# Biases of the last stage summed in the banks by TensorE, silu and product read from the banks

## The chip, the cores and the metric

One Trainium2 chip; the kernel runs on 8 cores, each with the same program on its own 16 time steps of all 16 batches (256 rows of 256 channels, as two row tiles of 128). The metric is the device time of one execution, in microseconds, of the slowest core; lower is better. The cores exchange nothing.

## The reference

Eight gated residual layers over x (16 batches, 128 steps, 256 channels): four attention-like layers and four feed-forward ones. The change concerns the last one, a feed-forward layer in 8-bit activations and ternary weights, hidden width 1024:

```python
def bit_linear(x, w, b):
    gamma_x = jnp.clip(jnp.max(jnp.abs(x), axis=-1, keepdims=True), 1e-05, None)
    scale_x = 127.0 / gamma_x
    x_dq = jnp.clip(jnp.round(x * scale_x), -128.0, 127.0) / scale_x
    ...
    gamma_w = jnp.clip(jnp.mean(jnp.abs(w)), 1e-05, None)
    w_dq = jnp.clip(jnp.round(w / gamma_w), -1.0, 1.0) * gamma_w
    ...
    return jnp.einsum('bsd,hd->bsh', x_ste, w_ste) + b
gate = jax.nn.silu(bit_linear(x, gate_w, gate_b))
val = bit_linear(x, val_w, val_b)
return bit_linear(gate * val, out_w, out_b)
...
x = x + jnp.tanh(g_ffn[3]) * _L3_ffn_ref(_layernorm(x, axis=-1), ...)
```

## The kernel before

The program is a chain of stages, each a block in which every engine has its own hand-written instruction list; at a block's end all engines meet, and the next block starts at 237.2 us for the last one. Within a block, order comes from the lists and from semaphores alone. The stages that matter are channel attention (`channel_attention_phase`), the SwiGLU layer (`gated_phase` with `routed` false), causal attention (`causal_attention_phase`) and the last stage (`bit_phase`). `keep_busy(count)` issues 2 x count small bf16 products that compute nothing; they stand where TensorE would be idle.

In `bit_phase` the row tiles are r = 0, 1 (each 128 rows) and the hidden width is cut into halves i = 0, 1 of 512. VectorE normalises both tiles (L128), takes their peaks (L2064), one size and one reciprocal for both (L2067, L2068), rounds by adding a large constant (L2070) and converts to bf16 queries (L2074). TensorE, behind 76 fillers (L2208), transposes the queries (L2213), ScalarE copies them (L2168), and TensorE makes gate and value of each (r, i) with two products of 512 columns each (L2222), in four banks. VectorE turns each gate bank into scale x bank + bias (L2082, `gate`), ScalarE does silu of that (L2177) and scales the value bank (L2174), and GpSimd adds the value bias (L2198). The product gate x value (L2041) is on VectorE for three of the four (r, i) and on GpSimd for the last. Then per row tile: peaks of each half (L2091), size (L2096, L2100), inverse (L2104), rounding (L2109, both halves on VectorE), conversion (L2113); TensorE transposes (L2231), ScalarE copies (L2182), TensorE multiplies by the output weights (L2240), VectorE adds scale x bank to a base (L2121), and SP stores. The base is x + gated output bias, made by GpSimd at the stage's start (L2190, L2194). 92 more fillers (L2225) stand between gate/value and the transposes.

The two hidden biases are loaded in the causal stage as full 128-row tiles (L1786 to L1788), and the same stage has GpSimd make the block queries of 7 of 8 groups (L1794). In the SwiGLU stage GpSimd only computes the norm's power (L121). The mean weight sizes `g.gw` and their inverses `g.gw_inv` exist since the channel-attention stage.

## Time and profile before

| | us |
|---|---|
| median of 3 runs (lowest, highest) | 264.53 (263.46, 265.20) |
| the profiled execution | 264.37 |
| its span on the slowest core, core 0 | 262.5 |
| spans of the other cores | 260.1 to 261.7 |
| busy in the span: TensorE, VectorE, ScalarE, GpSimd | 219.2, 168.4, 133.7, 109.8 |

The span runs from the first to the last instruction of a core; what is left to the execution's time lies around it. A share of busy time is an average over very different stages, so a stage is read by what its engines wait for.

### The profile page before, as it was taken

Reading aid. Unit: us, or ns where it says so; the run is one execution under the profiler, and the core shown is the slowest. Engines: PE = TensorE matmul, PEld = TensorE weight load, DVE = VectorE, ACT = ScalarE, POOL = GpSimd, SP = SyncE. Lnnn points to the kernel's source line nnn. Section 1 sums busy time; section 2 is a strip of 40 time slices with the busy share of each in tenths; the row PEclk is TensorE's granted clock in tenths of the full one; section 3 lists DMA queues with packets and bytes.
Section 4 is the critical chain, followed back from the end, with each engine's and each line's share of the span. In section 5 each row is a group of like instructions: output and inputs, shape, how many; then the busy total and the mean of one; then the engine's idle time right before and its main releaser. Section 6 shows DMA issues by size and latency. Waiting matters only on the chain. (4 is left out here: it accounts for less than half of the span.)

```text
span 262.5 us, 6610 instructions; the slowest of 8 cores (260.1 to 262.5 us)
## 1 busy us (share of the span) xinstructions
PE 219.2 (83%) x2654; PEld 189.7 (72%) x2655; DVE 168.4 (64%) x397; ACT 133.7 (51%) x278; POOL 109.8 (42%) x115
## 2 busy tenths in 40 slices
PE   0058999899899979999998988877799789997962
PEld 0034589887789979999988865545599768886651
DVE  0699587555635677455547868869616555667893
ACT  1477470397144376466425066677645247832711
POOL 1386201396710199788701099500100178004640
PEclk9999999999999999999999999999999999999999
DMA  5999999996230035640003800000000140000001
GB/s 104 293 356 327 330 320 328 353 257 194 104 124 0 2 84 165 233 120 2 0 2 103 304 1 4 2 0 2 0 2 0 26 157 4 2 2 2 0 2 40
DMA packets 9293, 28.57 MB, mean 109 GB/s; under 512 B 1390, under 2 KB 2542, under 8 KB 8240
## 3 DMA queue, kind: packets, MB, share of 16 engines
q1 hardware_dynamic: 9024, 27.33, 32.5%
q0 software_dynamic: 240, 0.83, 1.1%
q8 instruction: 21, 0.34, 0.5%
q14 instruction: 8, 0.07, 0.1%
HBM read 27.90 MB, written 0.26 MB: 107 GB/s over the span
## 5 line engine op out<-in xcount | busy, mean ns | idle before, releaser
L1227 POOL TENSOR_TENSOR experts_low<-ahead_moe_raw,experts_high 128x768 fp32r<-128x768 f32 x18 | 34.9, 1949 | 21.3 <-ACT experts_high L1195 21.3
L163 PE MATMUL wkv_ps_free<-all_ones_bf 128*128 128x128 bf16 x304 | 21.1, 234 | 13.7 <-POOL wkv_shift L446 13.7
L163 PEld LDWEIGHTS wkv_ps_free<-all_ones_bf 128*128 128x128 bf16 x304 | 19.5, 105 | 16.6 <-issue 15.3
L1499 DVE TENSOR_REDUCE ca_neg_max<-ca_ps_m 128x2 fp32r<-128x512 f32 x32 | 20.5, 685 | 3.4 <-PE ca_ps_m L1619 3.4
L1573 ACT ACTIVATE ca_prob<-ca_ps_s 128x512 f32<-128x512 f32 x32 | 16.5, 603 | 9.0 <-PE ca_ps_s L1640 8.3
L1268 DVE TENSOR_TENSOR moe_hid_l<-moe_hid,moe_hid_h 128x512 fp32r<-128x512 f32 x13 | 13.8, 1062 | 8.9 <-ACT moe_hid_h L1218 8.9
L867 POOL TENSOR_TENSOR experts_low<-ahead_moe_raw,experts_high 128x768 fp32r<-128x768 f32 x8 | 16.3, 2060 | 1.2 <-DVE ret_yn L824 1.0
L1234 DVE TENSOR_TENSOR moe_silu<-moe_silu,moe_ps_u 128x512 f32<-128x512 f32 x13 | 8.9, 687 | 11.2 <-ACT moe_silu L1201 11.2
L1328 PE MATMUL moe_ps_y<-experts_high,moe_hid_h 128*128 128x256 f32 x52 | 14.8, 285 | 0.6 <-DVE moe_hid_l L1268 0.6
L1307 PE MATMUL moe_ps_g<-experts_xh,experts_high 128*128 128x256 f32 x52 | 14.2, 294 | 1.3 <-POOL experts_low L1227 1.3
L1195 ACT CAST experts_high<-ahead_moe_raw 128x768 fp32r<-128x768 f32 x18 | 14.9, 829 | 0.4 <-PE moe_ps_y L1328 0.4
L1218 ACT CAST moe_hid_h<-moe_hid 128x512 fp32r<-128x512 f32 x13 | 8.1, 620 | 13.6 <-DVE moe_hid L1255 13.6
L1328 PE MATMUL moe_ps_y<-experts_low,moe_hid_h 128*128 128x256 f32 x52 | 14.7, 283 | 0.0
L1328 PE MATMUL moe_ps_y<-experts_high,moe_hid_l 128*128 128x256 f32 x52 | 14.7, 283 | 0.0
L1887 ACT ACTIVATE causal_prob<-causal_ps_s,causal_neg 128x128 f32<-128x128 f32 x32 | 11.3, 369 | 6.5 <-DVE causal_neg L1819 6.4
L1307 PE MATMUL moe_ps_g<-experts_xh,experts_low 128*128 128x256 f32 x52 | 13.6, 283 | 0.0
L1307 PE MATMUL moe_ps_u<-experts_xh,experts_low 128*128 128x256 f32 x52 | 13.6, 283 | 0.0
L1307 PE MATMUL moe_ps_u<-experts_xh,experts_high 128*128 128x256 f32 x52 | 13.6, 283 | 0.0
L1201 ACT ACTIVATE moe_silu<-moe_ps_g 128x512 f32<-128x512 f32 x13 | 7.8, 597 | 10.3 <-PE moe_ps_u L1307 10.3
L1640 PE MATMUL ca_ps_s<-ca_qs_max,all_kst 32*128 32x256 f32 x64 | 7.9, 324 | 5.4 <-ACT ca_prob L1573 5.4
L1307 PEld LDWEIGHTS moe_ps_g<-experts_xh,experts_high 128*128 128x128 f32 x52 | 9.9, 191 | 1.9 <-issue 1.0
L1794 POOL TENSOR_TENSOR causal_qbd<-causal_qt,all_causal_hmask 128x128 f32<-128x128 f32 x28 | 10.5, 410 | 2.1 <-ACT causal_qt L1871 2.1
(372 smaller groups left out, 667.8 us busy)
## 6 DMA issues: line engine op xcount, KB each, us to landing
ahead_moe_raw<-in_moe_w SPq DMA_DIRECT2D x13, 768.0 KB, 4.7
swi_w_swi_raw<-in_swi_w SPq DMA_DIRECT2D x1, 2304.0 KB, 9.5
wkv_xs<-in_x_all SPq DMA_DIRECT2D x4, 512.0 KB, 9.0
all_v<-in_ctx SPq DMA_DIRECT2D x2, 1024.0 KB, 13.6
all_vt<-in_ctx_t SPq DMA_DIRECT2D x1, 2048.0 KB, 24.6
all_bit_wq<-in_ca_k SPq DMA_DIRECT2D x1, 1024.0 KB, 18.1
ahead_ret_pack<-in_ret_pack SPq DMA_DIRECT2D x1, 1024.0 KB, 21.0
all_bit_raw<-in_bit_gate_w SPq DMA_DIRECT2D x1, 1024.0 KB, 23.6
```

Of the source, the lines that this page charges most:

```text
L163: nc.tensor.matmul(bank[:, 0:P], g.ones_bf[:], g.ones_bf[:], start=True, stop=True)
L867: nc.gpsimd.tensor_tensor(g.low[:, t % RING], g.moe_raw[:, t % RAW], g.high[:, t % RING], ALU.subtract).then_inc(w_low, 1)
L1195: nc.scalar.copy(g.high[:, t % ring], g.moe_raw[:, t % RAW]).then_inc(high_ready, 1)
L1227: nc.gpsimd.tensor_tensor(g.low[:, t % ring], g.moe_raw[:, t % RAW], g.high[:, t % ring], ALU.subtract).then_inc(low_ready, 1)
L1234: nc.vector.tensor_tensor(silu[:, p % 2], silu[:, p % 2], ps_u[p % 2][:], ALU.mult).then_inc(prod_ready, 1)
L1268: nc.vector.tensor_tensor(hid_l[:, p % 2], hid[:, p % 2], hid_h[:, p % 2], ALU.subtract).then_inc(hid_l_ready, 1)
L1307: ins = nc.tensor.matmul(dst[:, cols], wt[:, t % ring, at], xt[:, h], start=(m == 0), stop=(m == 3 * CH - 1))
L1328: ins = nc.tensor.matmul(ps_y[:, r], ht[:, p % 2, at], wt[:, t % ring, 2 * C:3 * C], start=(t == 0 and m == 0 and r == 0), stop=(t == tile ...
L1499: nc.vector.tensor_reduce(neg_max[:, u % 2, :, m, MAXROW:MAXROW + 1], ps_m[(NBLK * u + m) % 3][:], AX.X, ALU.max, negate=True).then_inc(ma ...
L1573: nc.scalar.activation(prob[:, u % 3, m], ps_s[e % 3][:], ACT.Exp).then_inc(s_taken, 1)
L1794: ins = eng.tensor_tensor(qbd[:, b, h], qt[:, h, b].rearrange("p (o t) -> p o t", o=1).to_broadcast([P, HH, TO]), hmask[:].rearrange("p (i ...
L1887: nc.scalar.activation(prob[:, n % 2, i], ps_s[n % 2][:, i], ACT.Exp, bias=neg[:, u:u + 1], accum_out=total[:, u:u + 1]).then_inc(prob_rea ...
```

## The change

Both hidden biases are divided by the weight size, split by GpSimd into a high and a low part in fp32r (`split_bias`: the gate's in the SwiGLU stage, the value's in the causal stage, where the output bias is gated too), and kept on 64 rows, of which four are not zero. In `bit_phase` the inverse of each row's activation size is turned from a column into a row: ScalarE scales the identity by it, TensorE multiplies 64 rows of ones with that diagonal, ScalarE copies the bank as the high part and VectorE subtracts for the low part. A third product of 64 rows by 512 columns then adds the bias into each gate and value bank. ScalarE's silu reads the gate bank with the scale, and VectorE's product reads the value bank with its scale; `gate`, the value scaling, GpSimd's additions and its product are gone. The queries are made for row tile 0 completely before row tile 1. The rounding of each second half goes to ScalarE. The base waits for the queries. Fillers: 60 and 12 for 76, 8 for 92, and 16 new ones after row tile 0's output. The bias loads move to the channel-attention stage. Declarations are left out below.

```diff
+def scale_bias(nc, pool, g):
+
+    pool.wait_ge(g.bias_loaded, 16 * 2)
+    for n in range(2):
+        for m in range(2):
+            nc.gpsimd.tensor_scalar(g.bias_scale[:, n, m:m + 1], g.gw_inv[0:2 * ROW, n:n + 1],
+                                    g.bias_raw[:, 2 * HID + m:2 * HID + m + 1], None, ALU.mult).then_inc(g.bias_scaled, 1)
+    pool.wait_ge(g.bias_scaled, 4)
+
+
+def split_bias(nc, pool, g, n):
+
+    raw = g.bias_raw[:, n * HID:(n + 1) * HID]
+    nc.gpsimd.tensor_scalar(g.bias_high[:], raw, g.bias_scale[:, n, 0:1], None, ALU.mult).then_inc(g.bias_parts, 1)
+    nc.gpsimd.tensor_scalar(g.bias_low[:], raw, g.bias_scale[:, n, 1:2], None, ALU.mult).then_inc(g.bias_parts, 1)
+    pool.wait_ge(g.bias_parts, 2 * (n + 1))
+    nc.gpsimd.tensor_tensor(g.bias_rows[:, n], g.bias_high[:], g.bias_low[:], ALU.add).then_inc(g.bias_split, 1)
+    pool.wait_ge(g.bias_split, n + 1)
...
             source.norm.on_gpsimd(nc, pool, g)
-            if routed:
+            if not routed:
+                scale_bias(nc, pool, g)
+                split_bias(nc, pool, g, 0)
+            else:
...
+            sp.dma_start(g.bias_raw[:], a["bit_bias"]).then_inc(g.bias_loaded, 16)
+            sp.dma_start(g.out_bias[:], a["bit_out_b"]).then_inc(g.bias_loaded, 16)
...
-        @block.sync
-        def _(sp):
-            for n, name in enumerate(("bit_gate_b", "bit_val_b")):
-                sp.dma_start(g.bias[n][:], a[name]).then_inc(g.bias_loaded, 16)
-            sp.dma_start(g.out_bias[:], a["bit_out_b"]).then_inc(g.bias_loaded, 16)
...
+            pool.wait_ge(g.bias_loaded, 16 * 2)
+            nc.gpsimd.tensor_scalar(g.gated_bias[:], g.out_bias[:], g.gates[:, 7:8], None, ALU.mult).then_inc(
+                g.bias_gated, 1)
+            split_bias(nc, pool, g, 1)
+            pool.wait_ge(g.bias_gated, 1)
...
+            def normed(r):
+                one = slice(r, r + 1)
+                step(norm.apply(nc, xn[:, r], g.x, r))
+                step(nc.vector.tensor_reduce(peak[:, one], xn[:, r], AX.X, ALU.max, apply_absolute_value=True))
+
+            def queries(r):
+
+                one = slice(r, r + 1)
+                step(nc.vector.tensor_scalar(size[:, one], peak[:, one], 1e-5, 1.0 / 127.0, ALU.max, ALU.mult))
+                nc.vector.reciprocal(inv[:, one], size[:, one]).then_inc(sizes_inverted, 1)
+                dve.wait_ge(sizes_inverted, r + 1)
+                step(nc.vector.tensor_scalar(rnd[:, r], xn[:, r], inv[:, one], MAGIC_ROUND, ALU.mult, ALU.add))
+                nc.vector.tensor_scalar(qx[:, r], rnd[:, r], MAGIC_ROUND, 127.0, ALU.subtract, ALU.min).then_inc(
+                    q_ready, 1)
+                nc.vector.tensor_scalar(scale[:, r], g.gw[:, 0:2], size[:, one], None, ALU.mult).then_inc(
+                    scale_ready, 1)
...
+            def low_rows(r):
+
+                dve.wait_ge(inv_high, r + 1)
+                low = (slice(ROW, 2 * ROW), slice(r * P, (r + 1) * P))
+                nc.vector.tensor_tensor(inv_rows[low], ps_inv[low], inv_rows[low], ALU.subtract).then_inc(inv_low, 1)
 
             def product(r, i):
+                dve.wait_ge(val_made, 2 * r + i + 1)
                 dve.wait_ge(silu_ready, 2 * r + i + 1)
-                dve.wait_ge(val_ready, 2 * r + i + 1)
-                step.on(gate_times_value(nc.vector, r, i))
+                nc.vector.scalar_tensor_tensor(hid[:, r, half(i)], ps_v[i][:], scale[:, r, 1:2], act_g[:, r, half(i)],
+                                               ALU.mult, ALU.mult).then_inc(product_ready, 1)
...
 
+                dve.wait_ge(inverse_ready, r + 1)
+                step(nc.vector.tensor_scalar(hid[:, r, half(0)], hid[:, r, half(0)], inv_h[:, r:r + 1], MAGIC_ROUND,
+                                             ALU.mult, ALU.add))
                 for i in range(2):
-                    step.on(nc.vector.tensor_scalar(hid[:, r, half(i)], hid[:, r, half(i)], inv_h[:, r:r + 1],
-                                                    MAGIC_ROUND, ALU.mult, ALU.add))
-                for i in range(2):
-                    after(step.n - 1 + i)
+                    if i:
+                        dve.wait_ge(rounded_by_act, r + 1)
                     nc.vector.tensor_scalar(qh[:, r, half(i)], hid[:, r, half(i)], MAGIC_ROUND, 127.0, ALU.subtract,
                                             ALU.min).then_inc(h_ready, 1)
...
-            inputs()
+            normed(0)
+            queries(0)
+            normed(1)
+            low_rows(0)
+            queries(1)
             dve.wait_ge(scale_ready, NT)
-            dve.wait_ge(g.bias_loaded, 16 * 3)
-            for r in range(NT):
-                for i in range(2):
-                    gate(r, i)
+            low_rows(1)
             product(0, 0)
-            after(step.n)
             half_peak(0, 0)
             product(0, 1)
             after(step.n)
             after(step.n)
             step_size(0)
             sized = step.n
-
             product(1, 0)
             after(sized)
             inverse(0)
-            after(step.n)
+            half_peak(1, 0)
             rounded(0)
-            half_peak(1, 0)
-            dve.wait_ge(last_hid_ready, 1)
-            half_peak(1, 1)
+            product(1, 1)
             after(step.n - 1)
             guarded(1)
+            half_peak(1, 1)
             after(step.n)
             step_size(1)
             after(step.n)
             inverse(1)
-            after(step.n)
             rounded(1)
             after(step.n)
...
-            for r in range(NT):
+
+            def inverse_rows(r):
+                act.wait_ge(sizes_inverted, r + 1)
+                nc.scalar.activation(diag[:, r], g.ident[:], ACT.Identity, scale=inv[:, r:r + 1]).then_inc(diag_ready, 1)
+                act.wait_ge(inv_made, r + 1)
+                cols = slice(r * P, (r + 1) * P)
+                nc.scalar.copy(inv_rows[:, cols], ps_inv[:, cols]).then_inc(inv_high, 1)
+
+            def queries_turned(r):
                 act.wait_ge(qt_made, r + 1)
                 nc.scalar.copy(qxt[:, r].rearrange("p h t -> p (h t)"), ps_q[:, r, 0:C]).then_inc(qt_ready, 1)
+
+            def silu_of(r, i):
+                act.wait_ge(gate_made, 2 * r + i + 1)
+                nc.scalar.activation(act_g[:, r, half(i)], ps_g[i][:], ACT.Silu, scale=scale[:, r, 0:1]).then_inc(
+                    silu_ready, 1)
+
+            inverse_rows(0)
+            queries_turned(0)
+            inverse_rows(1)
+            act.wait_ge(scale_ready, 1)
+            silu_of(0, 0)
+            queries_turned(1)
+            silu_of(0, 1)
             act.wait_ge(scale_ready, NT)
+            silu_of(1, 0)
+            silu_of(1, 1)
+
+            def second_half_rounded(r):
+                act.wait_ge(inverse_ready, r + 1)
+                nc.scalar.activation(hid[:, r, half(1)], hid[:, r, half(1)], ACT.Identity, bias=plus_magic[:],
+                                     scale=inv_h[:, r:r + 1]).then_inc(rounded_by_act, 1)
+
+            act.wait_ge(magic_ready, 1)
             for r in range(NT):
-                for i in range(2):
-                    n = 2 * r + i
-                    act.wait_ge(val_made, n + 1)
-                    nc.scalar.activation(val[:, r, half(i)], ps_v[i][:], ACT.Identity, scale=scale[:, r, 1:2]).then_inc(
-                        val_scaled, 1)
-                    act.wait_ge(pre_ready, n + 1)
-                    nc.scalar.activation(act_g[:, r, half(i)], pre[:, r, half(i)], ACT.Silu).then_inc(silu_ready, 1)
-            for r in range(NT):
+                second_half_rounded(r)
...
+            nc.gpsimd.memset(plus_magic[:], MAGIC_ROUND).then_inc(magic_ready, 1)
             norm.on_gpsimd(nc, pool, g)
-            pool.wait_ge(g.bias_loaded, 16 * 3)
-
-            nc.gpsimd.tensor_scalar(gated_bias[:], g.out_bias[:], g.gates[:, 7:8], None, ALU.mult).then_inc(
-                bias_gated, 1)
-            pool.wait_ge(bias_gated, 1)
+            pool.wait_ge(q_ready, NT)
             for r in range(NT):
-                nc.gpsimd.tensor_tensor(base[:, r], g.x[:, r], gated_bias[:], ALU.add).then_inc(base_ready, 1)
-            for r in range(NT):
-                for i in range(2):
-                    pool.wait_ge(val_scaled, 2 * r + i + 1)
-                    nc.gpsimd.tensor_tensor(val[:, r, half(i)], val[:, r, half(i)], g.bias[1][:, half(i)],
-                                            ALU.add).then_inc(val_ready, 1)
-            pool.wait_ge(silu_ready, 2 * NT)
-            pool.wait_ge(val_ready, 2 * NT)
-            gate_times_value(nc.gpsimd, NT - 1, 1).then_inc(last_hid_ready, 1)
+                nc.gpsimd.tensor_tensor(base[:, r], g.x[:, r], g.gated_bias[:], ALU.add).then_inc(base_ready, 1)
...
-            keep_busy(nc, g, ps_y[:, 0:C], 38)
-            for r in range(NT):
+
+            def turn_queries(r):
+                wait(pe, inv_low, r)
+                pe.wait_ge(diag_ready, r + 1)
+                nc.tensor.matmul(ps_inv[:, r * P:(r + 1) * P], g.ones[:, 0:2 * ROW], diag[:, r], start=True,
+                                 stop=True).then_inc(inv_made, 1)
                 pe.wait_ge(q_ready, r + 1)
                 wait(pe, qt_ready, r)
                 for h in range(CH):
...
-            for r in range(NT):
-                pe.wait_ge(qt_ready, r + 1)
-                for i in range(2):
-                    for bank, w, made, read in ((ps_g[i], gate_w, gate_made, pre_ready),
-                                                (ps_v[i], val_w, val_made, val_scaled)):
-                        wait(pe, read, 2 * (r - 1) + i + 1)
-                        for h in range(CH):
-                            ins = nc.tensor.matmul(bank[:], qxt[:, r, h], w[:, h, half(i)], start=(h == 0),
-                                                   stop=(h == CH - 1))
-                        ins.then_inc(made, 1)
-            keep_busy(nc, g, ps_y[:, 0:C], 46)
+
+            def gate_and_value(r, i):
+                both = ((ps_g[i], gate_w, gate_made, silu_ready), (ps_v[i], val_w, val_made, product_ready))
+                for bank, w, made, read in both:
+                    wait(pe, read, 2 * (r - 1) + i + 1)
+                    for h in range(CH):
+                        nc.tensor.matmul(bank[:], qxt[:, r, h], w[:, h, half(i)], start=(h == 0), stop=False)
+                for n, (bank, w, made, read) in enumerate(both):
+                    pe.wait_ge(inv_low, r + 1)
+                    nc.tensor.matmul(bank[:], inv_rows[:, r * P:(r + 1) * P], g.bias_rows[:, n, half(i)], start=False,
+                                     stop=True).then_inc(made, 1)
+
+            keep_busy(nc, g, ps_y[:, 0:C], 30)
+            turn_queries(0)
+            keep_busy(nc, g, ps_t_fill, 6)
+            pe.wait_ge(qt_ready, 1)
+            gate_and_value(0, 0)
+            turn_queries(1)
+            gate_and_value(0, 1)
+            pe.wait_ge(qt_ready, NT)
+            gate_and_value(1, 0)
+            gate_and_value(1, 1)
+            keep_busy(nc, g, ps_y[:, 0:C], 4)
 
...
+                if r < NT - 1:
+                    keep_busy(nc, g, ps_g[0], 8)
...
-    a["bit_gate_b"] = rows(w["L3_ffn_gate_b"])
-    a["bit_val_b"] = rows(w["L3_ffn_val_b"])
+    bias_rows = np.zeros((2 * ROW, 2 * HID + 2), np.float32)
+    for block in (0, ROW):
+        bias_rows[block:block + 2, 0:HID] = np.asarray(w["L3_ffn_gate_b"])
+        bias_rows[block:block + 2, HID:2 * HID] = np.asarray(w["L3_ffn_val_b"])
+        bias_rows[block:block + 2, 2 * HID:] = [[1.0, 0.0], [-1.0, 1.0]]
+    a["bit_bias"] = bias_rows
```

## Rows read from the trace of the kernel before

**Rows 1.** Windows of core 0; columns: stretch, length, busy time of each engine, clock, DMA.
```profile
247.00:257.38 10.38, 6.97 (x108) 5.98 (x104) 10.14 (x24) 2.81 (x6) 5.47 (x4) 1.00 0.01 2
257.38:262.49 5.11, 1.50 (x15) 0.85 (x12) 1.15 (x3) 1.07 (x2) 0.00 (x0) 1.00 0.15 51
```

**Rows 2.** Timeline of the last stage's opening: start, duration, engine, operation, [idle before].
```profile
237.20 4.26 PEld L163 LDWEIGHTS bit_ps_y<-all_ones_bf 128*128 128x128 bf16 x76 [0.84 <-issue]
...
237.91 0.69 POOL L121 TENSOR_TENSOR bit_rstd<-bit_var,all_minus_half 128x2 f32<-128x2 f32 x1 [15.83 <-DVE bit_var L111]
...
238.64 1.04 DVE L128 TENSOR_SCALAR bit_xn<-all_x,bit_mean_var,bit_rstd 128x256 f32<-128x256 f32 x2 [0.88 <-POOL bit_rstd L121]
239.60 0.73 DVE L2064 TENSOR_REDUCE bit_peak<-bit_xn 128x1 f32<-128x256 f32 x2
239.61 1.41 POOL L2194 TENSOR_TENSOR bit_base<-all_x,bit_gated_bias 128x256 f32<-128x256 f32 x2
240.36 0.69 DVE L2067 TENSOR_SCALAR bit_size<-bit_peak 128x2 f32<-128x2 f32 x1
241.09 0.17 DVE L2068 RECIPROCAL bit_inv<-bit_size 128x2 f32<-128x2 f32 x1
241.29 0.61 DVE L2070 TENSOR_SCALAR bit_rnd<-bit_xn,bit_inv 128x256 f32<-128x256 f32 x2
241.82 0.49 DVE L2074 TENSOR_SCALAR bit_qx<-bit_rnd 128x256 bf16<-128x256 f32 x2
...
242.48 0.37 ACT L2168 COPY bit_qxt<-bit_ps_q 128x256 bf16<-128x256 bf16 x1 [3.80 <-PE bit_ps_q L2213]
```

**Rows 3.** Timeline of VectorE where the SwiGLU stage normalises.
```profile
189.69 0.74 DVE L128 TENSOR_SCALAR swi_in_xn<-all_x,swi_in_mean_var,swi_in_rstd 128x256 f32<-128x256 f32 x2 [0.88 <-POOL swi_in_rstd L121]
```

**Rows 4.** Operations on the hidden tile, last stage: count, duration ns min/median/max, starts.
```profile
L2091 DVE TENSOR_REDUCE bit_peaks_h<-bit_hid x4: 669/672/686, 248.1 to 254.7; 128x1 f32<-128x512 f32 x4
L2109 DVE TENSOR_SCALAR bit_hid<-bit_hid,bit_inv_h x4: 473/485/1294, 251.6 to 256.2; 128x512 f32<-128x512 f32 x4
L2113 DVE TENSOR_SCALAR bit_qh<-bit_hid x4: 414/418/421, 253.2 to 257.0; 128x512 bf16<-128x512 f32 x4
L2041 DVE TENSOR_TENSOR bit_hid<-bit_act_g,bit_val x3: 677/1046/1066, 247.0 to 250.8; 128x512 f32<-128x512 f32 x3
```

**Rows 5.** Timeline of TensorE, the f32 product with causal_blocks.
```profile
230.88 0.39 PE L1942 MATMUL causal_ps_f<-causal_placed,all_causal_blocks 128*128 128x128 f32 x2
```

**Rows 6.** Line 1831, causal stage: count, duration ns min/median/max, starts.
```profile
L1831 DVE TENSOR_TENSOR causal_placed<-causal_rec,all_causal_slots x8: 291/292/593, 216.1 to 232.1; 128x128 f32<-128x128 f32 x8
```

**Rows 7.** Timeline of the last stage, gate, value and last conversions.
```profile
243.54 0.59 PE L2222 MATMUL bit_ps_v<-all_bit_wq,bit_qxt 128*128 128x512 bf16 x2
...
243.85 3.23 DVE L2082 SCALAR_TENSOR_TENSOR bit_pre<-bit_ps_g,bit_scale,bias_bias 128x512 f32<-128x512 f32 x4 [1.27 <-PE bit_ps_g L2222]
...
244.24 0.69 ACT L2174 ACTIVATE bit_val<-bit_ps_v,bit_scale 128x512 f32<-128x512 f32 x1 [0.56 <-PE bit_ps_v L2222]
...
256.62 0.76 DVE L2113 TENSOR_SCALAR bit_qh<-bit_hid 128x512 bf16<-128x512 f32 x2
```

**Rows 8.** Windows of core 0, the SwiGLU stage.
```profile
188.20:208.00 19.80, 18.30 (x182) 17.50 (x182) 8.82 (x22) 8.40 (x14) 0.69 (x1) 1.00 0.00 1
```

**Rows 9.** Groups of GpSimd instructions: count, busy us, mean ns, idle before.
```profile
L1462 POOL TENSOR_TENSOR swi_w_swi_low<-swi_w_swi_raw,swi_w_swi_high 128x768 fp32r<-128x768 f32 x6 | 10.9, 1824 | 0.5
...
L2190 POOL TENSOR_SCALAR bit_gated_bias<-bias_out_bias,all_gates 128x256 f32<-128x256 f32 x1 | 0.9, 937 | 0.0
```

**Rows 10.** Timeline of VectorE in the causal stage.
```profile
227.30 0.69 DVE L1819 TENSOR_REDUCE causal_neg<-causal_ps_s 128x4 f32<-128x512 f32 x1 [1.44 <-PE causal_ps_s L1917]
...
236.20 0.43 DVE L148 BATCH_NORM_STATS2 all_stats<-all_x 128x6 f32<-128x256 f32 x1
```

**Rows 11.** Windows of core 7, its tail after the last conversion.
```profile
255.72:261.74 6.02, 2.64 (x16) 1.52 (x13) 1.15 (x3) 1.07 (x2) 0.00 (x0) 0.50 0.13 44
```

**Rows 12.** Spans and mean granted clock of the cores.
```profile
core 7: 261.7 us, clock 0.985
```

69 lines of the change are left out of this document (30 added, 39 removed).

## The prediction

> **What bounds the kernel now.** I read the page first: 262.5 us on the slowest core, inside an execution of 264.37 us (the table above has both). The diff touches one long stretch, the last stage, and puts small pieces of work into two stages before it, so I cut the span by stage next. In the last stage, which begins at 237.2, the reader should see that from 247.00 to 257.38 DVE is busy for 10.14 of 10.38 us, with TensorE and ScalarE far below [rows 1]: here VectorE's own queue sets the end. Behind it comes a tail of 5.11 us (transposes, copies, down product, one DVE operation, store) which the change leaves as it is. The opening, from the timeline [rows 2], is a dependent chain too: variance, power on GpSimd, normalise, peak, size, reciprocal, round. Neighbours on VectorE overlap by 0.08 (two conversions of 0.418 take 0.76 [rows 4, 7]), dependent ones start 0.03 to 0.035 after the end (241.09 + 0.17 to 241.29). Two rows there are too long for what they do. The 128x2 size takes 0.69 us, though a 128x2 reciprocal takes 0.17; it starts under GpSimd's second base row (239.61, 1.41 us in all) and ends with it. The two normalising operations take 1.04 us together, where the same pair in the SwiGLU stage, with GpSimd idle, takes 0.74 [rows 2, 3]. Last I read the hidden tile's own operations [rows 4]: DVE products of 1046 and 1066 ns beside a running GpSimd and 677 ns without, and a rounding of 1294 ns where its like takes 473 to 485. GpSimd beside VectorE costs VectorE time, and the change takes GpSimd out of exactly this stretch.
>
> **Opening of the last stage, new order.** The 0.10 us memset ahead of the power lies before 237.9, where GpSimd waits for the variance anyway, so it costs nothing; with that cover gone it costs 0.10. Row 0 alone: normalise 0.41 (238.64 to 239.05; half of the undisturbed 0.74 and of the overlap), peak 0.40, size and reciprocal 0.17 each, with 0.035 between dependent operations: the reciprocal is there at 239.9. Round 0.35 and convert 0.29: queries at 240.6, against 242.1 before. Row 1's normalise and peak follow, to 241.5.
> TensorE opens with 60 fillers instead of 76. Their weight loads took 4.26 us [rows 2], so 60 end at 237.20 + 3.36 = 240.56. Then the f32 product with the diagonal, 0.39 like the nearest f32 product of 128 columns [rows 5]: 241.0. ScalarE copies 64x128 (at most the 0.37 of its 256-column copy, I take 0.29): 241.3. VectorE subtracts 32x128 from the bank, 0.29 as for a 128x128 tensor-tensor (fastest 291 ns) [rows 6]: 241.7. The queries' copy ends at 241.6, four products at 0.216 each (0.216 is what the second adds to the first's 0.38 in the pair's 0.59) [rows 7] end issue at 242.5, then both bias products.
> The bias product, 64 rows of fp32r against 512 columns, has no row. Below it stands the bf16 product of the same columns, 0.216; above, an f32 product is issued as two instructions [rows 5], so 0.43. I take 0.216, since in the SwiGLU stage, where most products are fp32r of 256 columns, 182 instructions took 18.30 us, 0.10 each [rows 8]. Gate ready at 242.9, value at 243.2.
> Row 1's diagonal product must queue behind these in TensorE's order: 243.4. ScalarE, whose order is diagonal, copy, silu, reaches its first silu only after that copy (243.7), although the bank is ready at 242.9; silu 0.68 including a scale, as the 0.69 of the activation from a bank [rows 7]. First product on VectorE: 244.3, against 247.0 before. **Gain here 2.69 us.** It comes from four bank reads of 3.23 us on DVE [rows 7] that are gone, less what the two inverse rows put in.
>
> **The hidden chain on VectorE, 244.31 on.** Four products from the bank, each 0.75 like the removed scalar-tensor-tensor from a bank (3.23 for four in a row) [rows 7]: 3.00. Four peaks of 0.67 [rows 4]: 2.68. Six small operations (guard, size, inverse, per row) of 0.16: 0.96. Two roundings of 0.48 instead of four: 0.96. Four conversions of 0.42: 1.68. One scale 0.22. Sum 9.50; some ten dependent steps add 0.035 each (+0.35) and some thirteen overlaps take 0.08 each (-1.04): 8.82. Before, first product to last conversion took 257.38 - 247.00 = 10.38. **Gain here 1.56 us**, mainly the held rounding (1.29) that no longer meets GpSimd, and a second half of 0.48 twice, now on ScalarE. The price of that move: ScalarE needs 0.69 (one pointer, a bank) to 0.88 (DVE's pair, above any row of one) for it, and VectorE asks 0.86 after the inverse: 0 to 0.07 on row 1; row 0 has ScalarE to itself from 248.1.
> Is it really VectorE that is late? The second silu is ready at 245.3, VectorE asks for it at 245.7; the third at 246.65, asked at 247.3; the fourth's value bank is free early, asked at 250.0. Slack 0.4, 0.6 and over 2. So TensorE and ScalarE hide behind DVE, if a bias product is 0.216. The conversions end at 253.13. The 16 fillers after row 0's output end near 252.5, before row 1's conversion at 252.8. The tail follows at its 5.11.
>
> **Work moved ahead.** The three bias loads leave SP's queue in the causal stage and come as two at the end of SP's list in the channel-attention stage, behind all that anyone there waits for: nothing on the path, and they land some 50 us before use. If they were late, GpSimd would be late with the bias, and after it TensorE at 242.5.
> In the SwiGLU stage GpSimd was busy 0.69 of 19.80 us [rows 8]: four 64x1 multiplies and three 64x1024 operations have room. By rows: a multiply with a pointer took 0.94 for 256 columns, a subtraction 1.82 for 768 [rows 9]. A wide multiply lies between 0.94 and 3.75 (four times as wide), the addition near 2.4. So split 4.3 to 9.9 and the small four at most 3.7: over by 203.3, before 207. But the small four start just as VectorE normalises, and TensorE, busy 18.30 of 19.80 there, waits for exactly that. Price between nothing (they touch 64 elements) and the whole 0.30 (1.04 less 0.74); I take 0.30, as the only row of such a meeting shows it. The subtraction for hid_l, with two SBUF inputs, may also run slower beside the split, but TensorE is then still in its up products and asks for it later.
> GPSIMD Engine Reference (the Trainium skill), Key points, says that GpSimd shares its SBUF interfaces with VectorE and contends with 2-port operations and those with two SBUF inputs. This speaks against the change's early work; the rows at 1.04 and 0.74 agree; by the rule the sum bears the 0.30, without it 260.3 would stand.
> In the causal stage GpSimd is free from 237.91 - 15.83 = 222.08 [rows 2]. Base bias 0.94 and second split of 4.3 to 9.9 end at 227.3 to 232.9; the stage's last VectorE operation ends at 236.63 [rows 10]. Covered by 3.7 us at least; beyond it the next stage's barrier would be late one for one.
>
> **Sum.** 264.37 - 2.69 - 1.56 + 0.30 = 260.42. The profiled execution stands 0.16 below the median of 264.53, so 260.6 for the median, 1.5% faster.
>
> **Rivals.** (1) *The clock drops in the new gaps.* On core 7 the granted clock stood at 0.50 in its tail, and that tail took 6.02 us, core 0's at 1.00 took 5.11 [rows 1, 11]: 0.91 more. Before the drop TensorE had run its long fillers and then had about 1.8 us of pause and short bursts. The change leaves 8 fillers where 92 were, so the thin stretch starts 4 us earlier, with the second output still to come, and the 16 new fillers at half speed take 1.8 us in place of 0.9: with row 0's output at half speed they end some 0.8 after row 1 is converted. On the core that ends last: 260.6 + 0.9 + 0.8 = 262.3. For it: a core whose mean is 0.985 lost it there in this very execution [rows 12]. Against: the slowest core stayed at 1.00 through the same kind of pause [rows 1], and the new pause is not longer (1.6 to 1.8).
> TensorE: Matmul & The Clock Gate (the Trainium skill), What's actually happening, has the throttled state as the default which activity releases; by it this rival's 262.3 holds on cores whose thin stretch is judged idle, and core 7's 0.50 agrees.
> (2) *A bias product is two instructions.* Then 0.43 more before the first product and about 0.2 where the fourth silu meets ScalarE's first rounding: 261.2. For it: f32 does so. Against: the SwiGLU rows.
> (3) *Slower than before: GpSimd's wide operations hold VectorE in the causal stage.* The size operation was held until GpSimd's ended. If each of the three wide ones (3.75, 3.75, 2.4) held VectorE for its length, less the 1.44 that it idles before a maximum [rows 10], 9.9 - 4.3 = 5.6 would land on the path: 266.2. It decides from 3.95 us of such holding on. Against: beside the query products on GpSimd the placing took 593 ns at worst and 291 at best [rows 6], and the rest reads banks.
> (4) *The change does not shorten the chain*, because ScalarE's order (copy of row 1 before the first silu) waits for something later than I think; each us late there is a us of gain lost, and 1.4 of it bring the result within 1%: 262.0.
>
> **How the numbers follow.** Forecast 0.58 (its own range 259.8 to 261.0), clock 0.20, two instructions 0.10, late silu 0.08, slower 0.04. The low end takes the SwiGLU cost as nothing (-0.30) and 0.5 for small operations that I rounded up: 259.7. The high end takes in the clock rival, 262.3; what is left out is the slower one (0.04) and about 0.15 at the edges of the others. One per cent, about what a measurement of this kernel can tell from no change, lies at 261.9. Faster: 0.58 + 0.10 + 0.04 of the late silu + 0.06 of the clock (where it drops only on cores that end early) = 0.78; within: 0.18; slower 0.04.
>
> **What would show it.** Right: size and normalise at 0.15 and 0.41; products of 0.75 from the banks with VectorE at 95% from the first product to the last conversion, 8.8 us; that first product 7.1 us after the stage's start; bias products 0.216 apart; the SwiGLU pair near 1.0. Wrong: VectorE idle before a product with ScalarE or TensorE named (rivals 2, 4), a clock of 0.50 in the last 10 us of the slowest core (1), a causal stage over 29.2 us (3).

## The result and the profile after

| | before | after |
|---|---|---|
| median (lowest, highest), us | 264.0 (263.09, 265.20) | 261.28 (260.94, 261.45) |
| profiled execution | 264.37 | 261.15 |
| span of its slowest core | 262.5 (core 0) | 258.9 (core 7) |
| ratio with 95% interval | | 0.9893 (0.9847 to 0.9939) |

1.1% faster; the forecast was 1.5%. A second sitting of the same kernel gave 262.03 and 0.9919 (0.989 to 0.9949). Some executions of any kernel fall into a slower state, with one group of four cores at a lower clock; times and ratios here and below are those of the others. So the direction and the range held, while the size was 0.7 us off on the forecast of 260.6, and the code's part of the gain was off by more, as the stages show. Each stage is cut at its first variance, and all eight cores agree within 0.04 us (the tail excepted):

| stage, us | before | after | difference | forecast |
|---|---|---|---|---|
| SwiGLU | 19.85 | 20.35 | +0.50 | +0.30 |
| causal attention | 29.09 | 29.20 | +0.11 | 0 |
| last stage, start to first product | 9.77 | 7.63 | -2.14 | -2.69 |
| first product to last conversion | 10.38 | 8.99 | -1.39 | -1.56 |
| sum | | | -2.92 | -3.95 |

The tail behind it is 5.04 to 6.27 us, by core. The two profiled spans differ by 3.63: 3.53 less in the last stage up to its last conversion, 0.62 more in the stages ahead, 1.16 more in the tail (core 0's 5.11 against core 7's 6.27), and 1.87 less because core 7 reached the channel-attention stage that much earlier than core 0 did before. The last two are the core's lot in one execution, so what follows is argued from stage lengths.

Windows of core 7, the answer to [rows 1] and [rows 11] (same columns), with the spans of two cores behind it:

```profile
235.98:243.60 7.62, 7.62 (x90) 5.52 (x90) 4.75 (x19) 3.78 (x9) 2.23 (x4) 1.00 0.01 2
243.60:252.59 8.99, 7.78 (x49) 4.42 (x49) 8.73 (x22) 4.81 (x8) 0.00 (x0) 0.88 0.00 0
252.59:258.86 6.27, 2.65 (x25) 2.00 (x23) 1.16 (x4) 1.07 (x2) 0.00 (x0) 0.77 0.12 42
```

```profile
core 0: 257.2 us, clock 0.998
...
core 7: 258.9 us, clock 0.990
```

VectorE is busy for 8.73 of 8.99 us in the middle stretch and sets its end, apart from 0.09 us that the third product loses to its silu (below). New is that TensorE is busy in 7.78 of them, and that the clock mean is 0.88: on this core the granted clock fell to half 14.38 us into the stage, for 3.41 us. The tail of 6.27 is that fall's: cores without it need 2.42 us from the last conversion to VectorE's last operation, this one 3.63.

The opening of the last stage on core 7, the answer to [rows 2]:

```profile
235.95 3.37 PEld L163 LDWEIGHTS bit_ps_y<-all_ones_bf 128*128 128x128 bf16 x60 [0.84 <-issue]
...
237.42 0.41 DVE L128 TENSOR_SCALAR bit_xn<-all_x,bit_mean_var,bit_rstd 128x256 f32<-128x256 f32 x1 [0.91 <-POOL bit_rstd L121]
237.87 0.42 DVE L2090 TENSOR_REDUCE bit_peak<-bit_xn 128x1 f32<-128x256 f32 x1
238.32 0.15 DVE L2095 TENSOR_SCALAR bit_size<-bit_peak 128x1 f32<-128x1 f32 x1
238.50 0.16 DVE L2096 RECIPROCAL bit_inv<-bit_size 128x1 f32<-128x1 f32 x1
...
241.53 0.18 PEld L2265 LDWEIGHTS bit_ps_g<-bias_bias_rows,bit_inv_rows 64*128 64x128 f32 x1 [0.42 <-issue]
241.53 0.50 PE L2265 MATMUL bit_ps_g<-bias_bias_rows,bit_inv_rows 64*128 64x512 f32 x1
...
242.66 0.26 ACT L2197 CAST bit_inv_rows<-bit_ps_y 64x128 fp32r<-64x128 f32 x1 [1.23 <-PE bit_ps_y L2249]
...
242.82 0.68 ACT L2205 ACTIVATE bit_act_g<-bit_ps_g,bit_scale 128x512 f32<-128x512 f32 x1
...
243.60 0.75 DVE L2113 SCALAR_TENSOR_TENSOR bit_hid<-bit_ps_v,bit_scale,bit_act_g 128x512 f32<-128x512 f32 x1 [0.30 <-ACT bit_act_g L2205]
```

Row 0's reciprocal ends 2.69 us into the stage (238.67 less 235.98), as forecast. What is late lies behind that: the four gate and value products begin 4.60 us into the stage instead of 4.4, and the bias product's weight load then waits 0.42 us with nothing named but its own issue. The first gate bank is complete at 242.03, yet the first silu begins at 242.82, behind the copy of row 1's inverse.

GpSimd's new pieces in the SwiGLU stage, and the subtraction on VectorE that one of them meets (the second fence: count, min/median/max in ns, starts):

```profile
L1106 POOL TENSOR_SCALAR bias_bias_high<-swi_w_bias_raw,bias_bias_scale 64x1024 fp32r<-64x1024 f32 x1 | 2.9, 2861 | 0.1
L1107 POOL TENSOR_SCALAR bias_bias_low<-swi_w_bias_raw,bias_bias_scale 64x1024 f32<-64x1024 f32 x1 | 2.9, 2855 | 0.0
L1109 POOL TENSOR_TENSOR bias_bias_rows<-bias_bias_high,bias_bias_low 64x1024 fp32r<-64x1024 f32 x1 | 2.4, 2395 | 0.1
L1098 POOL TENSOR_SCALAR bias_bias_scale<-all_gw_inv,swi_w_bias_raw 64x1 f32<-64x1 f32 x4 | 1.2, 315 | 0.0
```

```profile
L1291 DVE TENSOR_TENSOR swi_hid_l<-swi_hid,swi_hid_h x3: 692/693/1625, 196.2 to 201.4; 128x512 fp32r<-128x512 f32 x3
...
L128 DVE TENSOR_SCALAR swi_in_xn<-all_x,swi_in_mean_var,swi_in_rstd x2: 397/410/423, 187.8 to 188.2; 128x256 f32<-128x256 f32 x2
```

The normalising pair beside the four small multiplies took 397 and 423 ns, 0.74 us from first start to last end (187.84 to 188.58), exactly as in [rows 3]. One subtraction of three took 1625 ns: the one beside the addition. It began 1.07 us before the addition's end and ended 0.55 behind it.

### The profile page after: what moved, and what is told of

The parts are those of the page before. It is cut to its first block and busy times, and to the rows that moved or that the text cites. A ratio compares the mean times of both kernels' runs of the same rounds, so it can differ in the third digit from the quotient of the medians.

```text
span 258.9 us, 6504 instructions; the slowest of 8 cores (255.9 to 258.9 us)
## 1 busy us (share of the span) xinstructions
PE 219.8 (85%) x2595; PEld 187.8 (73%) x2595; DVE 166.4 (64%) x396; ACT 134.3 (52%) x280; POOL 120.5 (47%) x121
## 5 line engine op out<-in xcount | busy, mean ns | idle before, releaser
L867 POOL TENSOR_TENSOR experts_low<-ahead_moe_raw,experts_high 128x768 fp32r<-128x768 f32 x8 | 16.3, 2056 | 1.2 <-DVE ret_yn L824 1.0
L1330 PE MATMUL moe_ps_g<-experts_xh,experts_high 128*128 128x256 f32 x52 | 14.2, 294 | 1.3 <-POOL experts_low L1250 1.3
```

Of the source, the lines that this page charges most:

```text
L867: nc.gpsimd.tensor_tensor(g.low[:, t % RING], g.moe_raw[:, t % RAW], g.high[:, t % RING], ALU.subtract).then_inc(w_low, 1)
L1330: ins = nc.tensor.matmul(dst[:, cols], wt[:, t % ring, at], xt[:, h], start=(m == 0), stop=(m == 3 * CH - 1))
```

## The experiments

Stage lengths come from one profiled execution and repeat to 0.03 us from run to run, so a length decides where a time would not. Times are given beside the kernel before on the same chip (264.1 to 264.3). "One execution" marks a kernel of which only one time is known.

### The changed kernel again

> The changed kernel once more, as the yardstick of this chip. Its profiled run had the SwiGLU stage at 20.35 us (19.85 before), the causal stage at 29.2 (29.1), the last stage up to the last conversion at 16.62 (20.15) and tails of 5.0 to 6.3 us. The first three come from fixed instruction lists and should repeat within 0.03 on all cores. Theory A (the clock makes the tail): the long tails go with a granted clock of 0.50 during the second output or ahead of it, on whichever cores have it this time. Rival: the same cores 4, 6, 7 are long whatever their clock. Ratio to before 0.986 to 0.993.

262.03 us, ratio 0.9919 (0.989 to 0.9949). The stage lengths were the same to 0.03. The tail was 5.03 to 5.07 on five cores, 5.45 on one, and 6.25 to 6.27 on cores 1 and 4, where it had been cores 4, 6 and 7. The two long ones are again those whose clock was at half from 14.4 us on, for 3.41 us: theory A. Which core loses the clock changed between these two executions; what it costs such a core did not.

### Without the split

```diff
-    nc.gpsimd.tensor_scalar(g.bias_high[:], raw, g.bias_scale[:, n, 0:1], ...)
-    nc.gpsimd.tensor_scalar(g.bias_low[:], raw, g.bias_scale[:, n, 1:2], ...)
-    pool.wait_ge(g.bias_parts, 2 * (n + 1))
-    nc.gpsimd.tensor_tensor(g.bias_rows[:, n], g.bias_high[:], g.bias_low[:], ALU.add)
+    nc.gpsimd.tensor_copy(g.bias_rows[:, n], raw)
```

> Leaves out the division by the weight size and the split of both biases: GpSimd only casts each 64x1024 bias to fp32r (near 1.1 us in place of 8.1), so the hidden biases are wrong; the four small multiplies before them stay. Theory B: the SwiGLU stage's extra 0.50 us is VectorE's first hid_l subtraction held by GpSimd's wide addition (1625 ns beside it, 693 before); then hid_l is back at 0.69 and the stage at 19.85 to 19.9. Rival (what the prediction on record said): the extra comes from the four small multiplies meeting the normalising pair; then the stage stays at 20.15 or more. Causal stage: 29.10 by B, since the two placings of 810 to 900 ns also met the wide operations. Last stage unchanged at 16.62.

260.56 us in one execution; the hidden biases are wrong in this kernel. SwiGLU 19.63 to 19.78, causal 29.08 to 29.12, first product 7.63 and last conversion 16.62, as with the split. The subtraction in this kernel (count, min/median/max in ns, starts):

```profile
L1288 DVE TENSOR_TENSOR swi_hid_l<-swi_hid,swi_hid_h x3: 691/692/693, 196.2 to 200.9; 128x512 fp32r<-128x512 f32 x3
```

The four small multiplies are still there, so they are not the price: the wide split beside VectorE is, with 0.57 to 0.72 us in this stage and 0.11 in the causal one. The SwiGLU stage is even 0.07 to 0.22 us shorter than before the change and than theory B allowed (19.85 to 19.9), with the same 0.69 for each subtraction; why is open. In the causal stage the longest placing was 903 ns with the split and still 818 without, so which operation carries the 0.11 there is not shown. GPSIMD Engine Reference (the Trainium skill), Key points, which the prediction cited for the normalising pair, names VectorE's operations with two SBUF inputs, among others: the trace agrees at this subtraction (two SBUF inputs, 693 to 1625 ns).

### ScalarE splits the gate bias in its pause

```diff
+        act.wait_ge(g.bias_scaled, 4)
+        nc.scalar.activation(g.bias_high[:], g.bias_raw[:, 0:HID], ACT.Identity, scale=g.bias_scale[:, 0, 0:1])
+        nc.scalar.activation(g.bias_low[:], g.bias_raw[:, 0:HID], ACT.Identity, scale=g.bias_scale[:, 0, 1:2])
```

> The gate bias's high and low parts are made by ScalarE in the SwiGLU stage, in its pause between the normalised rows and the first gate bank (3.16 us idle there), and GpSimd only adds them, ahead of the first hidden tile's subtraction instead of under it. Theory B (the stage is longer only because that subtraction of VectorE took 1.63 us beside the addition): the addition is over by about 195.1 us, the subtraction is back at 0.69, SwiGLU 19.6 to 19.8 (as without any splitting), last stage as before, 16.62. Rival: ScalarE's two wide operations are longer than its pause and hold the first silu: SwiGLU 19.9 to 20.5, with ScalarE busy right up to the table load.

SwiGLU 19.46 to 19.52, causal 29.23, the last stage as changed; 260.57 us in one execution. GpSimd only adds the gate's two parts here; the value's it still makes alone in the causal stage. ScalarE and GpSimd on core 0:

```profile
189.91 1.16 ACT L1150 ACTIVATE bias_bias_high<-swi_w_bias_raw,bias_bias_scale 64x1024 fp32r<-64x1024 f32 x1
190.97 1.14 ACT L1152 ACTIVATE bias_bias_low<-swi_w_bias_raw,bias_bias_scale 64x1024 f32<-64x1024 f32 x1
192.13 1.28 ACT L1235 ACT_TABLE_LOAD   x1
193.42 0.84 ACT L1235 ACTIVATE swi_silu<-swi_ps_g,swi_w_unit 128x256 f32<-128x256 f32 x2
```

```profile
192.26 2.40 POOL L1108 TENSOR_TENSOR bias_bias_rows<-bias_bias_high,bias_bias_low 64x1024 fp32r<-64x1024 f32 x1 [2.91 <-ACT bias_bias_low L1152]
```

ScalarE does in 1.16 us what took GpSimd 2.86. The addition is over at 194.66, before the subtraction at 195.5, which takes 693 ns again. The stage is shorter than theory B allowed (19.6 to 19.8), shorter even than before the change. In the changed kernel ScalarE sits idle for 3.16 us, then loads its table, and only then does the first silu; here the load stands directly behind the two operations and runs while TensorE still works on the banks. The changed kernel (core 7) for comparison:

```profile
192.81 1.28 ACT L1225 ACT_TABLE_LOAD   x1 [3.16 <-PE swi_ps_u L1330]
194.10 0.84 ACT L1225 ACTIVATE swi_silu<-swi_ps_g,swi_w_unit 128x256 f32<-128x256 f32 x2
```

The first silu begins 6.60 us into the stage instead of 7.68. Of these 1.08 us some 0.3 reach the stage's end (19.5 against 19.75 on most cores without the split), since the third pair of silus begins at 11.97 against 12.24. Why the load moved ahead of the wait was not tried by itself.

### The bias product: type, order and rows

Four kernels separate three suspects: the fp32r type, ScalarE's order, and the small weight tiles (64 rows for the bias, 64 columns for the diagonal product).

```diff
-    inv_rows = ph.sb("inv_rows", [2 * ROW, NT * P], F32R)
+    inv_rows = ph.sb("inv_rows", [2 * ROW, NT * P], BF16)
```

(and the same for the bias rows)

> The bias rows and the inverse rows are bf16 instead of fp32r (high and low parts each, so each factor keeps about 16 bits); nothing else changes. Theory C: the last stage misses its sum by 0.71 us because each pair of fp32r bias products costs 0.31 + 0.34 us of TensorE instead of 2 x 0.216, and the gate's result comes 0.12 later still (497 ns against 379); then the first silu starts about 0.45 earlier and start to last conversion falls from 16.62 to 16.1 to 16.2. Rival D: ScalarE's order (copy of the second inverse row before the first silu) is what makes the first silu late; then it moves only by what TensorE gains ahead of that copy, under 0.25, and the stage reads 16.4 or more. Time: 0.4 us less than the changed kernel by C.

261.21 us, ratio 0.9889 (0.9863 to 0.9915). First product 7.50, last conversion 16.41 (16.62 with fp32r): rival D's number, above theory C's. The bf16 product has a weight load of 92 ns instead of 183, but its load still waits 0.42 us. SwiGLU came down to 20.10 to 20.14 and the subtraction to 1387 ns: an addition that writes bf16 takes 2.15 us instead of 2.40, and the subtraction again ends 0.55 behind it. The causal stage, with the whole split still in it, is back at 29.07 to 29.12.

```diff
             inverse_rows(0)
             queries_turned(0)
-            inverse_rows(1)
+            inverse_diagonal(1)
             act.wait_ge(scale_ready, 1)
             silu_of(0, 0)
+            inverse_copied(1)
             queries_turned(1)
```

(VectorE's `low_rows(1)` moves behind `product(0, 0)`)

> One order changed: ScalarE does the first silu before it copies row 1's inverse, and VectorE subtracts row 1's low part after the first product instead of before it. In the changed kernel the first silu starts 0.79 us after its gate bank is complete, behind that copy (rival 4 of the prediction). Two bounds are disputed behind it. Theory G: the pace of TensorE sets what follows (one gate and value block per 1.63 us), so the first product comes 0.8 us earlier (7.63 to 6.8 us after the stage's start), but the second product can only start 0.1 earlier, and the last conversion comes at 16.5 to 16.6 instead of 16.62. Rival H: ScalarE's order alone is what the whole chain waits for; then the last conversion comes 0.5 to 0.8 earlier, at 15.8 to 16.1. The stages ahead: unchanged, 20.35 and 29.20.

First product 6.97 instead of 7.63, last conversion 16.62, unchanged to the hundredth: theory G's mechanism, at the edge of its numbers. 0.66 us at the first product is worth nothing at the end, because the gate banks come at TensorE's pace: in both kernels the third silu ends 10.58 us into the stage and the third product begins at 10.68. 262.64 us in one execution.

> The same order with both bias operands in bf16 (which alone brought the first product to 7.50 and the last conversion to 16.41). Theory G (two bounds, each covering the other): first product at 6.7 to 6.8, second and third product each 0.2 earlier than with bf16 alone, last conversion at 16.1 to 16.25. Rival H (ScalarE's order alone): last conversion at 15.6 to 15.8. If bf16 and the order only add up (0.21 + what the order alone gives), 16.3 to 16.4. SwiGLU 20.12 and causal 29.09 as with bf16 alone.

First product 6.87, last conversion 16.27: 0.35 together, where bf16 alone gave 0.21 and the order alone nothing. Just above G's 16.1 to 16.25 and below the mere sum's 16.3 to 16.4: each of the two hides part of the other's worth, and neither is the large term. 260.9 us in one execution.

```diff
+KROWS = 128
-    inv_rows = ph.sb("inv_rows", [2 * ROW, NT * P], F32R)
+    inv_rows = ph.sb("inv_rows", [KROWS, NT * P], F32R)
-                nc.tensor.matmul(ps_inv[...], g.ones[:, 0:2 * ROW], diag[:, r], ...)
+                nc.tensor.matmul(ps_inv[...], g.ones[:, 0:KROWS], diag[:, r], ...)
```

(and so for the bias rows and their scales)

> The inverse rows, the ones behind them and the bias rows stand on 128 rows instead of 64; the 64 added bias rows are zero, so the sums are the same. fp32r as before. In the changed kernel TensorE stands still for 0.3 to 0.42 us in weight loading before the first bias product of each block and again before the next 128-row load, also where nothing is waited for (the fillers behind the last block, in the bf16 run too). Theory E: that is the switch between 128-row and 64-row weights. Then both pauses go: a block takes about 1.0 to 1.35 us instead of 1.63, the first product comes at 7.0 to 7.3, and the last conversion at 16.2 to 16.45 (ScalarE's order still holds the first silu). Rival: the pause is the semaphore wait that each bias product carries, or the change of type; then block 1.63, first product 7.63, last conversion 16.62. GpSimd's pieces in the two stages ahead work by row in parallel, so SwiGLU stays at 20.35 and causal at 29.20.

First product 7.13, last conversion 16.03: 0.59 earlier, still in fp32r, and below theory E's 16.2 to 16.45. SwiGLU (20.36 to 20.41) and causal as changed; 261.38 us in one execution. The edit widens two things, the bias products from 64 to 128 rows and the diagonal product from 64 to 128 columns. TensorE's weight loads of the first block, in the changed kernel and with 128 rows (core 7 of each):

```profile
240.79 0.31 PEld L2262 LDWEIGHTS bit_ps_v<-all_bit_wq,bit_qxt 128*128 128x128 bf16 x2
241.53 0.18 PEld L2265 LDWEIGHTS bit_ps_g<-bias_bias_rows,bit_inv_rows 64*128 64x128 f32 x1 [0.42 <-issue]
241.64 0.19 PEld L2265 LDWEIGHTS bit_ps_v<-bias_bias_rows,bit_inv_rows 64*128 64x128 f32 x1
242.18 0.19 PEld L2249 LDWEIGHTS bit_ps_y<-bit_diag,all_ones 128*64 128x64 f32 x2 [0.36 <-issue]
242.55 0.12 PEld L2254 LDWEIGHTS bit_ps_q<-all_ident_bf,bit_qx 128*128 128x128 bf16 x2 [0.17 <-issue]
```

```profile
238.15 0.31 PEld L2263 LDWEIGHTS bit_ps_v<-all_bit_wq,bit_qxt 128*128 128x128 bf16 x2
238.58 0.19 PEld L2266 LDWEIGHTS bit_ps_g<-bias_bias_rows,bit_inv_rows 128*128 128x128 f32 x1
238.79 0.19 PEld L2266 LDWEIGHTS bit_ps_v<-bias_bias_rows,bit_inv_rows 128*128 128x128 f32 x1
239.07 0.38 PEld L2250 LDWEIGHTS bit_ps_y<-bit_diag,all_ones 128*128 128x128 f32 x2
239.37 0.21 PEld L2255 LDWEIGHTS bit_ps_q<-all_ident_bf,bit_qx 128*128 128x128 bf16 x2
```

With 128 rows all three pauses (0.42 ahead of the bias loads, 0.36 behind them, 0.17 behind the diagonal's) are gone. From the second value product's load to the load behind the biases it takes 1.18 us with 64 rows and 0.70 with 128. Weight loads run ahead of their products, so a pause is not all cost: from product to product the same stretch takes 0.96 and 0.68. With 128 rows the two bias loads start 0.215 apart and their products end 0.23 apart, near the prediction's 0.216 for an fp32r product.

The semaphore waits are the same in both kernels, so they were not the cause; in the bf16 kernel the pauses were the same, so the type was not. What the type does change is the load that stands bare behind a pause: later blocks take 1.63 us in fp32r and 1.50 in bf16 with 64 rows, and 1.38 to 1.43 in fp32r with 128, waits for ScalarE or for VectorE to free a bank included. How the gain splits between rows and columns was not tried: the gate and value products of the first block begin 0.18 us earlier (4.42 us into the stage instead of 4.60), ahead of any bias product, so that much goes with the diagonal product's columns. TensorEngine Tiling (Array Packing) (the Trainium skill), Key Properties, says that changing the tiling mode drains TensorE, and Available Configurations there lists 64-row tiles as a mode of their own; by that rule each of the four blocks pays twice, and the trace agrees, with 0.36 to 0.42 us of idle weight loading at each change.

### Fillers behind row 0's output

```diff
-                if r < NT - 1:
-                    keep_busy(nc, g, ps_g[0], 8)
```

> Without the 16 fillers behind row 0's output. Theory A: on cores whose clock is at 0.50 there, the fillers at half speed hold row 1's transposes by 0.9 us (253.20 against a conversion at 252.26 on core 7); without them those tails fall from 6.25 to 5.3 to 6.05 us, depending on how long the clock stays at 0.50; cores at full clock keep 5.05. Rival: the fillers cost nothing and are what brings the clock back, so without them more cores have a clock of 0.50 to the very end and the slow tails stay at 6.0 or above on more than three cores. Time by A 0.2 to 0.6 us less than the changed kernel, by the rival 0 to 0.3 more.

260.5 us, ratio 0.9891 (0.9845 to 0.9937), with single executions from 260.22 to 262.47; stages unchanged; tails 5.04 to 5.27. One core, 5, lost the clock as in the changed kernel, 14.12 us into the stage, for 3.41 us, and its tail took 5.27. With the fillers such a core needs 6.24 to 6.27. The changed kernel's stretch at half speed, and what runs in it (core 7):

```profile
249.00:250.36 1.36, 0.97 (x11) 0.68 (x12) 1.36 (x5) 0.89 (x2) 0.00 (x0) 1.00 0.00 0
250.36:253.77 3.41, 3.41 (x29) 2.97 (x27) 2.76 (x8) 1.00 (x2) 0.00 (x0) 0.50 0.00 0
253.77:254.90 1.13, 0.68 (x9) 0.48 (x8) 0.00 (x0) 0.94 (x2) 0.00 (x0) 1.00 0.34 116
```

```profile
250.12 1.69 PE L2293 MATMUL bit_ps_y<-all_bit_wq,bit_qht 128*128 128x256 bf16 x8 [0.34 <-ACT bit_qht L2230]
...
251.60 1.91 PE L163 MATMUL bit_ps_g<-all_ones_bf 128*128 128x128 bf16 x16
251.83 0.76 DVE L2141 TENSOR_SCALAR bit_qh<-bit_hid 128x512 bf16<-128x512 f32 x2
...
253.31 0.84 PE L2284 MATMUL bit_ps_t<-all_ident_bf,bit_qh 128*128 128x128 bf16 x8
```

Row 1's first half is converted at 252.26, but its transposes queue behind the fillers until 253.2. These fillers, which compute nothing, cost nothing at full speed and 1 us at half: theory A, a little below its 5.3 to 6.05, on the one core that could show it.

### The kernel before with 8 fillers for 92

```diff
-            keep_busy(nc, g, ps_y[:, 0:C], 46)
+            keep_busy(nc, g, ps_y[:, 0:C], 4)
```

> The kernel before with 8 fillers in place of 92 between gate and value and the transposes. Stage lengths as before (19.85, 29.09, last conversion 20.14). Theory A (the fall of the clock follows the end of TensorE's dense work): on the cores that lose the clock, the fall comes about 3.5 us earlier than now (17.7 to 18.3 us into the stage), at 14 to 15, and its place moves with the fillers. If it then lasts 3.41 us as in the changed kernel, it is over before the tail, and from the last conversion to the last operation of VectorE it takes 2.42 to 2.65 on every core. Rival: the fall lasts until the end as before (about 10 us), then 3.42 on those cores. No change in the time beyond 0.5 us either way.

263.89 us in one execution, the kernel before 264.16: no difference. The stages were 19.85, 29.09 and 20.12. The fall came at 14.3 to 15.3 us into the stage on seven cores and at 12.0 on one (17.7 to 18.3 on five of eight in the profile of before): it moved with the end of TensorE's dense work, which lies at 9.94 instead of 14.63 us, as theory A has it, though not by the same amount on every core. It lasted 6.83 us on the seven, neither the 3.41 nor the 10 that were forecast, and now every core had it. From the last conversion to VectorE's last operation it took 2.62 to 3.08, where before it is 2.42 at full clock and 3.42 at half.

### Two parts of the gain undone

> VectorE rounds both halves again, as before the change, all else as changed. Theory: VectorE's queue is the bound from the third product on, so each of the two roundings costs its 0.44 (0.476 less the overlap of neighbours), less what VectorE waited for ScalarE's: last conversion at 17.3 to 17.5 instead of 16.62. Rival: ScalarE's rounding (0.80, longer than the 0.48) holds VectorE as much as it saves; last conversion within 0.2 of 16.62.

```diff
+                step(nc.vector.tensor_scalar(hid[:, r, half(1)], hid[:, r, half(1)], inv_h[:, r:r + 1], MAGIC_ROUND,
+                                             ALU.mult, ALU.add))
                 for i in range(2):
-                    if i:
-                        dve.wait_ge(rounded_by_act, r + 1)
```

```profile
L2136 DVE TENSOR_SCALAR bit_hid<-bit_hid,bit_inv_h x2: 477/482/486, 247.5 to 251.3; 128x512 f32<-128x512 f32 x2
L2138 DVE TENSOR_SCALAR bit_hid<-bit_hid,bit_inv_h x2: 485/486/486, 248.0 to 251.8; 128x512 f32<-128x512 f32 x2
```

Last conversion 17.66 instead of 16.62. Each second rounding on VectorE costs 0.52, its full 0.486 and the 0.035 of a dependent step, since it doesn't overlap its neighbours. The sign is the theory's; the size is above its 17.3 to 17.5. So 1.04 of the 1.39 us that the second stretch gained stand or fall with ScalarE's rounding. 261.6 us in one execution.

> GpSimd makes the base right after the norm's power again, as before the change, under row 0's normalise, peak and size. Theory (the prediction's reading of the two long rows, 0.69 and 1.04): the additions with two SBUF inputs hold VectorE's operations beside them: size goes from 0.153 to 0.35 or more, normalise from 0.41 to 0.45 to 0.6, and everything after comes 0.3 to 0.55 later: first product 7.95 to 8.2 instead of 7.63, last conversion about as much later, 16.9 to 17.2. Rival: the long size was a matter of its two columns or of its order in the queue; first product 7.63 to 7.7.

```diff
             norm.on_gpsimd(nc, pool, g)
-            pool.wait_ge(q_ready, NT)
             for r in range(NT):
```

```profile
234.57 1.46 POOL L2238 TENSOR_TENSOR bit_base<-all_x,bias_gated_bias 128x256 f32<-128x256 f32 x2
234.63 0.81 DVE L128 TENSOR_SCALAR bit_xn<-all_x,bit_mean_var,bit_rstd 128x256 f32<-128x256 f32 x1 [0.91 <-POOL bit_rstd L121]
235.48 0.42 DVE L2090 TENSOR_REDUCE bit_peak<-bit_xn 128x1 f32<-128x256 f32 x1
235.93 0.15 DVE L2095 TENSOR_SCALAR bit_size<-bit_peak 128x1 f32<-128x1 f32 x1
```

The first product came at 7.77, 0.14 later: neither theory (7.95 to 8.2) nor rival (7.63 to 7.7). Normalise is indeed held beside an addition, 0.81 us instead of 0.41, more than forecast. The peak isn't, and the size had only 0.1 us of addition beside it, so whether the long size of before [rows 2] was held in this way is not tested here. The trace of before speaks for it: on all eight cores the size starts 0.06 us behind GpSimd's second addition and ends 0.02 to 0.03 behind its end. 262.71 us in one execution. Of the 0.40 lost only 0.14 arrives, because 60 fillers keep TensorE until 3.4 us into the stage: in the changed kernel ScalarE's diagonal was ready at 239.10 and TensorE took it at 239.42.

### Four edits together

bf16 operands on 128 rows, the early silu, ScalarE's split of the gate bias, no fillers behind row 0's output.

> The changed kernel with four further edits: bias operands in bf16, on 128 rows, the early first silu, the gate bias split by ScalarE in its pause; and no fillers behind row 0's output. By the stage lengths seen so far: SwiGLU 19.45 to 19.5, causal 29.1, first product 6.4 to 6.5 us into the last stage, then VectorE's own chain of 8.9 to 9.1: last conversion at 15.3 to 15.6 (now 16.62). That is 2.0 us less than the changed kernel: 259.0 to 259.8 against 264.0 before, ratio 0.981 to 0.985. Rival: ScalarE (four silus, roundings, copies) becomes the bound once TensorE is fast, and VectorE waits between products: last conversion at 15.8 or later, 260 us.

259.25 us against 264.16, ratio 0.9811 (0.9784 to 0.9837): 1.9% faster than before, where the changed kernel has 1.1% and 0.8% in its two sittings. SwiGLU 19.48, causal 29.08, first product 6.59 and last conversion 15.94. The time is inside its forecast; the last conversion is later than the 15.3 to 15.6 forecast and reaches the rival's figure (15.8 or later), but not by its mechanism. VectorE from the first product on core 0, whose clock stayed at 1.00 in this stretch:

```profile
240.67 0.75 DVE L2124 SCALAR_TENSOR_TENSOR bit_hid<-bit_ps_v,bit_scale,bit_act_g 128x512 f32<-128x512 f32 x1 [0.72 <-ACT bit_act_g L2222]
241.46 0.28 DVE L2119 TENSOR_TENSOR bit_inv_rows<-bit_ps_y,bit_inv_rows 32x128 bf16<-32x128 f32 x1
241.77 0.69 DVE L2129 TENSOR_REDUCE bit_peaks_h<-bit_hid 128x1 f32<-128x512 f32 x1
242.49 0.75 DVE L2124 SCALAR_TENSOR_TENSOR bit_hid<-bit_ps_v,bit_scale,bit_act_g 128x512 f32<-128x512 f32 x1
243.16 0.14 DVE L2134 TENSOR_SCALAR bit_half_size<-bit_peaks_h 128x1 f32<-128x1 f32 x1
```

No row after the first has an idle time in front of it: ScalarE isn't waited for. VectorE's own chain has grown to 9.35 us, from 8.90 with 128 rows alone, by the subtraction between the first product and its peak (0.28 and a dependent step) and by the overlap lost there. So of the 0.54 won at the first product (7.13 to 6.59) only 0.09 arrives: the early silu pays back nearly nothing once VectorE is the bound, and by the runs of one edit each most of this version's gain is the 128 rows (0.59 us) and ScalarE's split (0.87). On the two cores that lost the clock (2 and 6, at 14.4 and 14.1 us) it stayed at half for 10.1 us, not 3.41.

## Why the prediction was right and where it was wrong

**Right: the mechanism and the direction.** VectorE's queue bounds the last stage's second stretch before and after, and taking work and GpSimd's company from it shortens the stage. The roundings (1.04 us) and the base that waits for the queries (0.14 us) were undone one by one; that the four bank reads are the opening's gain is read from the rows, 3.23 us of VectorE that are gone, and no run puts them back. Products took 0.74 to 0.75, normalise 0.41, size 0.15, the f32 diagonal 0.43 in two instructions, ScalarE's rounding 0.80 (forecast 0.69 to 0.88), and the bias loads were never waited for. Row 0's reciprocal came at +2.69, its queries at +3.41, as worked out.

**Wrong: "I take 0.216" for the bias product (0.50 us of the opening's 0.55).** The gate bank was complete at +6.05 (us into the stage) instead of +5.7, and the first silu, behind row 1's diagonal product and its copy, began at +6.84 instead of +6.5. The product itself does cost about 0.22; the term left out is the change between weights of 128 rows and columns and smaller ones, ahead of and behind the bias products and around the diagonal product. With 128 throughout, the gate bank is complete at +5.69 and the first product begins at +7.13, where the forecast has 7.1. The forecast bounded the product by a type (fp32r or f32), and its neighbours in [rows 8] have 128 rows, so neither bound could show the change. Rival 2 named a price of the right size (0.43) with the wrong cause. That the 128-row kernel meets 7.1 so closely is in part luck: the sum drops 0.07 at its end (243.7 and 0.68 make 244.38, not 244.31) and has nothing for the 0.10 from the silu's end to the product, while steps ahead were rounded up.

**Wrong: the slack of TensorE behind VectorE.** "Slack 0.4, 0.6 and over 2" rested on the same 0.216. The third silu is ready at +10.58 and the third product begins right behind it, at +10.68: no slack, and 0.09 us of the usual overlap lost. The run with the early silu shows the chain tied to TensorE's blocks of 1.63. Rival 4 had the place (the copy of row 1 before the first silu, bank ready 0.79 us before it) but not the consequence: removing it moved the end by nothing.

**Wrong: the place of the SwiGLU cost.** The step said that the pair normalised beside the small multiplies bears 0.30 and that TensorE "asks for it later" where hid_l is concerned. The pair bore nothing; hid_l bore 0.93, of which 0.50 shows in the stage. That 0.30 and 0.50 are near each other is luck. The wide multiply, 2.86, was inside its bounds of 0.94 and 3.75. The sum's 0 for the causal stage missed 0.11, which goes without the split. Rival 3's size, 5.6 us in the causal stage, is refuted; its idea of holding is what the one subtraction beside the addition shows.

**Mis-sized: the hidden chain, 8.99 for 8.82.** The durations add up to 9.58 us instead of 9.50 (the scale takes 0.27 where 0.22 was counted, a peak 0.686 where 0.67 was; row 1's scale ends behind the last conversion). Eight steps with a pause add 0.25 instead of 0.35, and twelve overlaps give back only 0.84 instead of 1.04. One more overlap would be there without the wait of the third product: the bf16 and the 128-row kernel have it, and their chain takes 8.90.

**The clock: rival 1 happened, but on some cores only.** On cores 4, 6 and 7 it fell to half 14.2 to 14.4 us into the stage, and conversion to last VectorE operation took 3.62 instead of 2.42. The forecast's +1.7 was too much, since the fall here lasted 3.41 us and was over before row 1's output: 1.20, of which the fillers are 1.0. That the fillers are 1.0 of it rests on one core of the run without them. On five of eight cores of before it was already 3.42, so in these executions the fall was rarer after the change and dearer. The forecast also took the tail as 5.11 "unchanged" on the core that ends last; core 7 ended last partly because it had the long one.

Together: 0.55 in the opening, 0.17 in the chain, 0.20 in SwiGLU and 0.11 in the causal stage are the 1.03 us between 3.95 and 2.92. Against the median the miss is smaller, 261.28 for 260.6, and that is luck: the forecast started from a median of 264.53, where all four times of the kernel before have 264.0. The range's low end is given as 259.8 and as 259.7; 260.6 less 0.30 and 0.5 is 259.8.

## What to carry to other kernels

When a new matmul goes between others, compare its weight's rows and columns with its neighbours' before its type: padding 64 to 128 with zeros saved 0.59 us here, while bf16 instead of fp32r gave 0.21. Work moved to an idle GpSimd is not free in its new stage: list the operations of VectorE that will run beside it, those with two SBUF inputs first, and see whether ScalarE has a pause instead. An order that makes the first item of a chain ready earlier pays only if the engine that feeds the later items keeps up, so ask for each item who is late, not for the first alone.

## What was not expected of the hardware

- A store's landing varies: from VectorE's last operation to SP's release took 1.75 us on most cores, but 2.2 to 3.5 on single cores of several runs (3.41 on core 0 of the early silu, 3.53 on core 0 with the early base), on cores with and without the fall of the clock. It moves the slowest core's time by up to 1.7 us, more than most of the differences sought, and its cause is open.
- The fall of the clock came in lengths of 3.41 us (the changed kernel and its variants but the last), 6.83 (seven cores with 8 fillers for 92) and about 10.1 to 10.6 (before, one core with 8 fillers for 92, and the four edits together). What makes it longer or shorter was not settled, nor why in the changed kernel only some cores have it.
- On 64x1024, a multiply with a pointer took GpSimd 2.86 us, longer than the addition of two tensors (2.40), and ScalarE 1.16. GpSimd's plain copy to fp32r of the same tile, in the run without the split, took 1.03.
